# Row maxima of attention from pairs of 64-row matmuls into two PSUM banks, keys projected ahead of queries

**Profiler page.** How to read it: one execution, slowest core, us unless ns; L and a number is a source line. 1 busy time by engine, 2 the same in 40 slices (tenths; PEclk the granted TensorE clock), 3 DMA queues, 4 the chain that set the end, 5 groups by cost and what they waited for, 6 DMA issues and landing times.

```text
span 3640.8 us, 102219 instructions
## 1 busy us (share of the span) xinstructions
PE 3510.6 (96%) x41808; PEld 2175.1 (60%) x41808; DVE 2456.7 (67%) x4436; ACT 2733.8 (75%) x4933; POOL 2506.8 (69%) x2108
## 2 busy tenths in 40 slices
PE   3899999999999999999999999999999999999998
PEld 2465665665666666666666666666666666666664
DVE  7776666766667676666666667676666667666664
ACT  4687777777777777777777777777777777777774
POOL 4476776676777776776777777767777677677675
PEclk7999999999999999999999999999999999999999
DMA  3122223223232232223223232232223223222221
GB/s 107 34 64 50 77 58 78 65 64 84 52 77 72 59 77 65 71 65 77 65 65 83 54 77 70 60 77 63 73 66 74 68 63 82 58 59 61 58 60 53
DMA packets 294356, 244.71 MB, mean 67 GB/s; under 512 B 169216, under 2 KB 267520, under 8 KB 293888
## 3 DMA queue, kind: packets, MB, share of 16 engines
q1 hardware_dynamic: 293888, 238.17, 26.0%
HBM read 69.74 MB, written 33.55 MB: 28 GB/s over the span
## 4 chain that ended last, share of the span: by engine, by line
PE 86%; DVE 6%; ACT 3%; issue 2%; POOL 2%; SPq 0%; DMA 0%; POOLq 0%; DVEq 0%; ACTq 0%
PE G L393 18%; PE S L438 11%; PE M L418 11%; PE S L439 10%; PE G L408 9%; PE G L472 9%; PE O L459 6%; PE O L457 6%; PE O L461 6%; DVE mx L849 2%; ACT phi L722 1%; ACT p L722 1%; POOL plo L1167 1%; DVE xh L821 1%; ACT qk L635 1%
## 5 line engine op out<-in xcount | busy, mean ns | idle before, releaser
L1167 POOL TENSOR_TENSOR plo<-p,phi 128x512 f16<-128x512 f32 x2048 | 2448.5, 1210 | 1044.3 <-ACT p L722 1037.2
L849 DVE TENSOR_REDUCE mx<-M 128x1 f32<-128x512 f32 x2048 | 1405.0, 689 | 1050.0 <-PE M L418 1043.4
L722 ACT ACTIVATE phi<-S 128x512 f16<-128x512 f32 x2048 | 1231.3, 601 | 717.0 <-PE S L439 685.5
L722 ACT ACTIVATE p<-S 128x512 f32<-128x512 f32 x2048 | 1228.8, 600 | 0.0
L457 PE MATMUL O<-vb,phi 128*128 128x65 f16 x8192 | 963.1, 193 | 12.8 <-POOL plo L1167 12.6
L459 PE MATMUL O<-vb,phi 128*128 128x64 f16 x8192 | 967.9, 195 | 0.0
L461 PE MATMUL O<-vb,plo 128*128 128x65 f16 x8192 | 960.3, 192 | 0.0
L457 PEld LDWEIGHTS O<-vb,phi 128*128 128x128 f16 x8192 | 773.9, 97 | 264.4 <-POOL plo L1167 24.2
L459 PEld LDWEIGHTS O<-vb,phi 128*128 128x128 f16 x8192 | 766.2, 97 | 238.7 <-issue 1.2
L438 PE MATMUL S<-qk 128*128 128x512 f16 x2048 | 778.8, 380 | 17.9 <-ACT p L722 17.6
L393 PE MATMUL G<-xh,wT 128*128 128x512 f16 x3072 | 778.2, 380 | 10.5 <-DVE xh L821 5.4
(11 more groups left out here) (102 smaller groups left out, 1865.2 us busy)
## 6 DMA issues: line engine op xcount, KB each, us to landing
qk<-qkhi SPq DMA_DIRECT2D x1024, 64.0 KB, 2.0
xin<-in_x_dram SPq DMA_DIRECT2D x64, 512.0 KB, 3.6
qk<-qklo SPq DMA_DIRECT2D x512, 64.0 KB, 2.0
yb<-in_x_dram SPq DMA_DIRECT2D x60, 512.0 KB, 4.3
out_dram<-yb SPq DMA_DIRECT2D x60, 512.0 KB, 2.9
qk<-mxs SPq DMA_DIRECT2D x256, 2.0 KB
oT<-in_L_conv_w_qkv_dram SPq DMA_DIRECT2D x12, 256.0 KB, 5.0
oT<-onh SPq DMA_TRANSPOSE x128, 3.2
```

The source lines that it names most:

```text
L722: e = nc.scalar.activation(dst[:, s % RING, :], S[s % 2][:, :], ACT.Exp, bias=math.log(P_UNIT), scale=float(D) ** -0.5 / QK_UNIT ** 2)
L849: nc.vector.reduce_max(mx2[:, i % NT, i // NT:i // NT + 1], M[i % 2][:, :], AX.X).then_inc(reduced, 1)
L1167: nc.gpsimd.tensor_tensor(plo[:, s % RING, :], p32[:, s % RING, :], phi[:, s % RING, :], ALU.subtract).then_inc(plo_done, 1)
```

**Starting point.**

| what | value |
|---|---|
| time, median of 3 runs (lowest to highest) | 3642.45 us (3642.35 to 3643.03) |
| time of the profiled execution / its span | 3642.53 us / 3640.8 us |
| granted TensorE clock, mean | 0.989 |
| TensorE matmuls (PE) busy | 3510.6 us, 96% |
| VectorE (DVE) busy | 2456.7 us, 67% |
| ScalarE (ACT) busy | 2733.8 us, 75% |
| GpSimd (POOL) busy | 2506.8 us, 69% |
| chain of waits, share of the span | PE 86%, DVE 6%, ACT 3% |
| maximum matmuls (L418), 2,048 of 128x512 | 380.7 ns each by record |
| their reductions (L849), 2,048 of 512 columns | 689 ns each |

**Task.**

```
x_norm = group_norm32(x, gamma, beta)
qkv = einsum('oc,bchw->bohw', w_qkv, x_norm) + b_qkv
q, k, v = split(qkv, 3, axis=1)                 # each b, 8 heads, d=64, n=1024
attn = softmax(einsum('bhdn,bhdm->bhnm', q, k) * d ** -0.5, axis=-1)
out = einsum('bhnm,bhdm->bhdn', attn, v).reshape(b, c, h, w)
return x + einsum('oc,bchw->bohw', w_proj, out) + b_proj
```

**Change tried.** A maximum tile now covers 128 queries and all 1,024 keys. It is two matmuls that contract over 64 rows each instead of 128: query hi times key hi of the first half of the keys from rows 0 to 63 (Q1, K1), and query hi times key hi of the second half from rows 64 to 127 (Q1, K2). The key's lo part is left out of the maxima. The pair writes the two banks of one tensor M, which one VectorE instruction reduces over 1,024 columns with its sign turned; the next pair waits for that reduction. The small reduction that joined the two halves is gone. A head has 8 such tiles instead of 16, at steps given by `EVEN_AT` and `ODD_AT`, always behind the other matmuls of the step. The four projections of a pair go key half 0, key half 1, query half 0, query half 1 (before: key 0, query 0, query 1, key 1).

```diff
-        M = [bank("M0"), bank("M1")]
+        M = ctx.enter_context(nc.psum_tensor("M", [P, HALVES, BANK], F32))
...
-        EVEN_AT = (*range(11, 21), *range(20, 26))
+        EVEN_AT = (14, 16, 18, 19, 21, 22, 24, 25)
+        ODD_AT = (27, 29, 31, 1, 3, 5, 7, 9)
...
         def max_tiles_at(p, t):
             if t <= 9:
-                return [(2 * p + 1, t + 6)]
+                return [(2 * p + 1, i) for i in range(3, NT) if ODD_AT[i] == t]
             if t >= 26:
-                return [(2 * p + 3, t - 26)]
-            return [(2 * p + 2, i) for i in range(HSTEPS) if EVEN_AT[i] == t]
+                return [(2 * p + 3, i) for i in range(3) if ODD_AT[i] == t]
+            return [(2 * p + 2, i) for i in range(NT) if EVEN_AT[i] == t]

         def is_key(group):
-            return group in (0, 3)
+            return group < 2
...
-            def max_tile(at, head, i):
-                par, hd, t, half = head // 2 % 2, head % 2, i % NT, i // NT
-                wait(pe, reduced, at(STEPS, HSTEPS * head + i - 1))
-                nc.tensor.matmul(M[i % 2][:, :], qk[:, par, hd, Q1, t * P:(t + 1) * P],
-                                 qk[:, par, hd, K1, half * BANK:(half + 1) * BANK],
+            def max_tile(at, head, t):
+                par, hd = head // 2 % 2, head % 2
+                q = slice(t * P, (t + 1) * P)
+                wait(pe, reduced, at(HEADS * NT, NT * head + t))
+                nc.tensor.matmul(M[:, 0, :], qk[0:D, par, hd, Q1, q], qk[0:D, par, hd, K1, 0:BANK],
+                                 start=True, stop=True)
+                nc.tensor.matmul(M[:, 1, :], qk[D:P, par, hd, Q1, q], qk[D:P, par, hd, K2, BANK:N],
                                  start=True, stop=True).then_inc(max_mm, 1)
...
-            def reduce_tile(at, head, i):
-                if i == 0:
-                    wait(dve, mx_neg, at(HEADS, head))
-                wait(dve, max_mm, at(STEPS, HSTEPS * head + i + 1))
-                nc.vector.reduce_max(mx2[:, i % NT, i // NT:i // NT + 1], M[i % 2][:, :], AX.X).then_inc(reduced, 1)
+            def reduce_tile(at, head, t):
+                if t == 0:
+                    wait(dve, mx_cast, at(HEADS, head))
+                wait(dve, max_mm, at(HEADS * NT, NT * head + t + 1))
+                nc.vector.tensor_reduce(nmx[:, t:t + 1], M[:, :, :].rearrange("p a n -> p (a n)"), AX.X, ALU.max,
+                                        negate=True).then_inc(reduced, 1)
...
             def cast_maxima(at, head):
-                nc.vector.tensor_reduce(nmx[:, :], mx2[:, :, :], AX.X, ALU.max, negate=True).then_inc(mx_neg, 1)
-                wait(dve, mx_neg, at(HEADS, head + 1))
```

More of the change, by code:

```diff
@@ L94, in groupnorm_attention @@
         yb = sb("yb", [P, 2, N], F32)
-        mx2 = sb("mx2", [P, NT, 2], F32)
         nmx = sb("nmx", [P, NT], F32)
@@ L165, in groupnorm_attention @@
         v_mm, v_hi, v_ready = sem("v_mm"), sem("v_hi"), sem("v_ready")
-        max_mm, reduced, mx_neg, mx_hi, mx_cast, mx_tr, mx_copied, mx_ready = (
-            sem(n) for n in ("max_mm", "reduced", "mx_neg", "mx_hi", "mx_cast", "mx_tr", "mx_copied", "mx_ready"))
+        max_mm, reduced, mx_hi, mx_cast, mx_tr, mx_copied, mx_ready = (
+            sem(n) for n in ("max_mm", "reduced", "mx_hi", "mx_cast", "mx_tr", "mx_copied", "mx_ready"))
         MX_PLACED = 2 * 16
@@ L302, in place_hi @@
             def place_hi(at, pair, group):
-                par, half = pair % 2, group // 2
+                par, half = pair % 2, group % 2
                 cols = slice(half * BANK, (half + 1) * BANK)
@@ L385, in project_qk @@
                 col = (pair % PAIRS + PAIRS * is_key(group)) * P
-                half = group // 2
+                half = group % 2
                 todo = [(k, w, h) for k in range(CT) for w, h in ((0, 0), (0, 1), (1, 0))]
@@ L433, in scores @@
                     if hd == 0:
-                        for group in (1, 2):
+                        for group in range(4):
                             wait(pe, lo_placed[group], at(LO_PLACED * PAIRS, LO_PLACED * (head // 2 + 1)))
@@ L497, in _ @@
             for j in range(2 * CT):
-                mm = nc.tensor.matmul(M[j // CT][:, (j % CT) * P:(j % CT + 1) * P], ones32,
+                mm = nc.tensor.matmul(M[:, j // CT, (j % CT) * P:(j % CT + 1) * P], ones32,
                                       diag[:, j, :], start=True, stop=True)
@@ L502, in _ @@
             pe.wait_ge(s_rowcp, 1)
-            mean_matmul(at, 0, M[1][:, 0:CT])
+            mean_matmul(at, 0, M[:, 1, 0:CT])
             transpose_weights(range(1 * CT, 2 * CT), G)
-            var_matmul(at, 0, M[1][:, 0:CT])
+            var_matmul(at, 0, M[:, 1, 0:CT])
             transpose_weights(range(2 * CT, 3 * CT), G)
@@ L522, in _ @@
             pe.wait_ge(var_read, 1)
[L523 to L526, removed]
+            for t in range(NT):
+                max_tile(at, 0, t)
+                if t % 2 == 1:
+                    transpose_weights([3 * CT + t // 2], O)
             pe.wait_ge(s_wtev_hi, WT)
@@ L529, in _ @@
             max_transpose(at, 0)
-            for i in range(6):
-                max_tile(at, 1, i)
+            for t in range(3):
+                max_tile(at, 1, t)
             scores(at, 0)
@@ L545, in batch @@
                             scores(at, s + 2)
-                        tiles = [(h, i) for h, i in max_tiles_at(p, t) if h < HEADS or not last]
-                        for h, i in tiles[:-1]:
-                            max_tile(at, h, i)
                         if t in (1, NT // 2 + 1):
@@ L591, in batch @@
                             max_transpose(at, head + 1)
-                        for h, i in tiles[-1:]:
-                            if h % 2 == 0 and i in (0, 4, 8):
-                                for group in {0: (0, 1), 4: (2,), 8: (3,)}[i]:
+                        for h, i in max_tiles_at(p, t):
+                            if h >= HEADS and last:
+                                continue
+                            if h % 2 == 0 and i in (0, NT // 2):
+                                for group in ((0, 1, 2), (3,))[i // (NT // 2)]:
                                     wait(pe, hi_placed[group], at(HI_PLACED * PAIRS, HI_PLACED * (p + 2)))
-                                    if is_key(group):
-                                        wait(pe, lo_placed[group], at(LO_PLACED * PAIRS, LO_PLACED * (p + 2)))
                             max_tile(at, h, i)
@@ L843, in outputs_lo @@
                                         ALU.subtract).then_inc(on_lo, 1)
-            def reduce_tile(at, head, i):
-                if i == 0:
-                    wait(dve, mx_neg, at(HEADS, head))
-                wait(dve, max_mm, at(STEPS, HSTEPS * head + i + 1))
-                nc.vector.reduce_max(mx2[:, i % NT, i // NT:i // NT + 1], M[i % 2][:, :], AX.X).then_inc(reduced, 1)
+            def reduce_tile(at, head, t):
[4 more added lines that the diff above has]
+                                        negate=True).then_inc(reduced, 1)
             def cast_maxima(at, head):
-                wait(dve, reduced, at(STEPS, HSTEPS * head + HSTEPS))
+                wait(dve, reduced, at(HEADS * NT, NT * (head + 1)))
                 wait(dve, mx_tr, at(HEADS, head))
-                nc.vector.tensor_reduce(nmx[:, :], mx2[:, :, :], AX.X, ALU.max, negate=True).then_inc(mx_neg, 1)
-                wait(dve, mx_neg, at(HEADS, head + 1))
                 nc.vector.tensor_scalar(mxp[:, 0:NT], nmx[:, :], 1.0 / MX_UNIT, None, ALU.mult).then_inc(mx_hi, 1)
@@ L983, in _ @@
             dve.wait_ge(s_rows, 1)
-            nc.vector.tensor_copy(vnorm_r, M[0][:, :])
-            nc.vector.tensor_copy(vbias_r, M[1][:, :]).then_inc(s_rowcp, 1)
+            nc.vector.tensor_copy(vnorm_r, M[:, 0, :])
+            nc.vector.tensor_copy(vbias_r, M[:, 1, :]).then_inc(s_rowcp, 1)
             evac_weights(0)
@@ L990, in _ @@
             weights_lo(1)
-            group_deviation(at, 0, M[1][:, 0:CT])
+            group_deviation(at, 0, M[:, 1, 0:CT])
             beta_products(2)
@@ L995, in _ @@
             evac_weights(1)
-            group_variance(at, 0, M[1][:, 0:CT])
+            group_variance(at, 0, M[:, 1, 0:CT])
             for op in range(5):
@@ L1019, in _ @@
             split_v(at, 0, 1, G[1])
-            for i in range(HSTEPS):
-                reduce_tile(at, 0, i)
+            for t in range(NT):
+                reduce_tile(at, 0, t)
             cast_maxima(at, 0)
             copy_maxima(at, 0)
-            for i in range(6):
-                reduce_tile(at, 1, i)
+            for t in range(3):
+                reduce_tile(at, 1, t)
             def batch(b, first=False, last=False):
```

**Effect.** New time over old: 1.0105, so slower.

The changed kernel takes 3681.18 us (median of 4, 3680.33 to 3681.33) against 3642.4 us (median of 4): 1.0105 times the time, 95% interval 1.0089 to 1.0121, or 38.8 us more. The profiled execution has a span of 3679.4 us at a mean granted TensorE clock of 0.988 (before 0.989), and from 400 to 3,600 us it is 1.00 in both, so the clock plays no part there.

What follows compares the result with a forecast made beforehand. TensorE's order of issue was taken to bound the kernel: 3642 us, less 218 for matmuls removed, plus 205 for shape changes and 50 for waits on the one M buffer, gave 3680 us, range 3465 to 3725.

Steps and rivals of the forecast that it cites:

- The two full matmuls removed were worth 0.43 us, and a pair side by side takes 0.21 us.: Saving on TensorE's stream where 64-row pairs replace two 128-row matmuls: 218 us over 1,024 pairs.
- 64 rows are another shape of the array, at 0.1 us each way, 205 us in all.: Cost around each pair on TensorE: 0.1 + 0.21 + 0.1 = 0.41 us a pair, giving back 205 of 218 us.
- Step 22 waits 0.4 us for the reduction.: Stall at the one M buffer: pairs follow after 1.6 us, but those of steps 21 and 22 are 1.2 us apart.
- Each of the two transpositions of the maxima waits about 0.2 us more.: Transpositions one step behind their last tile wait; with a 0.4 us stall, 0.8 us in 64 pairs of heads, 50 us.
- The shorter VectorE total is off the path.: VectorE's reduced total work was claimed not to affect the time; no term in the sum.
- The sum.: Whole-kernel time: 3642 - 218 + 205 + 50 = 3680 us.
- the case of free changes of shape: 64-row weights load ahead of time as 128-row ones do, with no shape price: 3642 - 218 + 50, about 3475 us.
- faster: Outcome that the changed kernel takes less time than before: chance 0.40, against 0.08 within 0.2% and 0.52 slower.

**Why the time came out as forecast, though two of its terms were off.**

The main cause first. The pair of 64-row matmuls gains no time on TensorE, since going to 64 rows and back costs 0.1 us each way, as much as running side by side saves; what is left is waiting. The kernel became 38.8 us slower mainly because there is now one maximum buffer with a reduction of 1.22 us on it instead of two with 0.69 us: with two pairs moved away from each other the kernel took 3655.8 us instead of 3681.2. The rest is mostly a stretch (steps 13 to 15) in which TensorE waits for ScalarE at the end and matmuls are free: three single tiles stood there and one pair does now, so that 0.22 us in a pair of heads, 14 us in all, was taken out where it saved nothing. With a second pair in that stretch the time fell by another 25.5 us, to 3630.3; that is more than was lost there, as it also fills room that the kernel before left unused (0.27 us of waiting).

- *The two full matmuls removed were worth 0.43 us, and a pair side by side takes 0.21 us.* Right. The halves start within 0.01 us of each other, and with every pair issued a second time right behind the first, a step with a pair grew by 0.22 us. The Trainium skill states this ("TensorE: Matmul & The Clock Gate", Part 3, on packing small matmuls): matmuls in different row groups run at once, and start some 4 ns apart. The trace agrees as far as its 0.01 us go.
- *64 rows are another shape of the array, at 0.1 us each way, 205 us in all.* Right, though it was read from a transposition with 16 columns. In the kernel before, 64 rows in place of 128 made each tile 0.21 us longer and the kernel 363 us slower. The Trainium skill has the rule ("TensorEngine Tiling (Array Packing)", section "Key Properties"): a change of the tiling mode drains TensorE, a change of tile within a mode does not. The trace agrees: weight loads, otherwise ahead of time, begin 0.1 us after the last streaming, and with two pairs in a row the price is paid once. The pair came to 0.41 us against 2 x 0.21: some 6 us less in all by the means over the steps, where 13 were forecast.
- *Step 22 waits 0.4 us for the reduction.* The right wait; it is 0.50 us, as a pair follows the last after 1.71 us and not after 1.6: 0.43 us until the reduction starts, 1.22 us for it, 0.06 us until the next pair.
- *Each of the two transpositions of the maxima waits about 0.2 us more.* Wrong: 0.04 us in step 10 and 0.02 in step 26. No working was given for the 0.2 us. In the trace the transposition starts 2.11 us after the last pair, right behind VectorE's last instruction, and TensorE comes to it at 2.08 us without waiting; in that stand 0.1 us for the return to the full array behind the pair and 0.1 us for the transposition's own change of shape, and without these two it would have waited about 0.2 us. With full rows in the pair, where the first of them is missing and the pair ends 0.2 us later, steps 10 and 26 grew by 0.15 and 0.09 us.
- *"The shorter VectorE total is off the path."* Right in the main: the length of a single reduction did harm, and 118 us less work bought little. It was not nothing, though: in the kernel before, the projection of step 0 waited for a value split on VectorE (5.1 us in 30 waits). This wait is gone, and step 0 is on average 0.11 us shorter than a tile less explains, some 6 us in all. Whether less work on VectorE or the new places of the reductions did it, no run separates.
- *Missing from the sum:* the stretch of steps 13 to 15, which ScalarE's copies and exponentials hold at 2.5 us from the first copy. Tiles taken out of it save nothing: 0.22 us in a pair of heads, 14 us in all. This was in the profile before, as 17.6 us in which the scores waited for the exponential.
- *The sum.* 38 us forecast, 38.8 measured, but the agreement is better than its terms: the transpositions' 0.4 us in a pair of heads was only 0.06, and 0.1 us more in step 22 and 0.22 us behind ScalarE, not forecast, stood in for it. That the middle value came out within 2 us is luck in this part; the range of 3465 to 3725 us held the case of free changes of shape as well, and "faster" had a chance of 0.40.

**What to carry to other kernels.**

Count visits to another array shape, not matmuls: in this kernel a single pair of 64-row halves between full-width matmuls comes out even (0.41 us against 0.42). By the same numbers, 0.2 us for a visit and 0.21 us for each pair in it, two different pairs in a row would be the first to gain, an estimate that no run tried. When two buffers of one bank become one of two banks, look at the shortest distance between two uses, and at what else stands behind the longer read in the same engine's order; moving the use alone can hand the wait to the next in line. Before matmuls are taken out of a step, see whether TensorE waits for another engine at its end: there they were free, and that is the place to put others.

**What the runs showed of the hardware beyond what was expected.**

- The price of the shape does not show as idle time of the matmul rows. In the page of the changed kernel TensorE was 95% busy with some 205 us of such stops in it, and in the kernel before with 64 rows alone, 363 us slower, it was busy for all of the 3,200 us from 400 to 3,600. The stops show in the weight loads, as idle time ended by "issue"; these sums hold more than the stops, since a load that is not ahead of time stands idle longer than the matmuls do. From the waits before and then after:

```profile
PEld M L418 <- issue: 4.1, 1, 4.1
```

```profile
PEld M L419 <- issue: 161.6, 372, 4.6
PEld S L440 <- issue: 153.5, 677, 0.4
```

- A 64-row matmul between full ones is dearer than the 128-row matmul it replaces: 0.42 us of the stream instead of 0.21 us. From one small shape to another costs 0.1 us as well: in the kernel before with 64 rows, the tile came 0.15 us after the start of a transposition with 16 weight columns that streams some 0.05 us. The two next to each other have three stops instead of four, and step 26, where they stand so, grew by 0.10 us (2.139 to 2.241) where the other steps grew by 0.21:

```profile
1799.94 0.22 PE L424 MATMUL O<-ident,mxp 128*16 128x128 f16 x1
1800.09 0.09 PEld L418 LDWEIGHTS M<-qk 64*128 64x128 f16 x1
```
